# Reordering ScalarE's weight splits in the prologue and moving two feed-forward products to later slots

## What was changed

1. The second slot's weights are tile 6 (channel tile 1), 7 to 10 (`ffu` of block 0) and 11 (C). ScalarE made the high parts of 7 before the first tap, of 8 to 10 after the exponentials, of 11 between the logarithm and its exponential, and of 12 (channel tile 2) after that. Now 7 to 9 stand before the first tap, 10 between two steps of the exponentials, 11 before the logarithm, and 12 between the logarithm and its exponential.
2. `ffg` of block 2 is done in slot 6 instead of 5, `ffu` of block 2 in slot 8 instead of 6. The stream of weights follows that order.
3. In the first group VectorE makes `c_t` after the first of a tile's three later taps instead of after the third.

```diff
     first = (
         {0: ("ffg", 0, 0), 1: ("ffu", 0, 0), SUMS: ("sums", 0, 0), 3: ("ffg", 1, 0), 4: ("ffu", 1, 0),
-         6: ("ffu", 2, 0)},
-        {1: ("c", 0, 0), 4: ("cols", 0, 0), 5: ("ffg", 2, 0)})
+         8: ("ffu", 2, 0)},
+        {1: ("c", 0, 0), 4: ("cols", 0, 0), 6: ("ffg", 2, 0)})
...
                 act.activation(e_z, e_z, ACT.Exp, scale=-1.0).then_inc(pro_act, 1)
+                split_high(second_slot[4])
                 act.wait_ge(pro_act, 3)
...
                 act.activation(dt, u_z, ACT.Ln).then_inc(pro_act, 1)
-                split_high(POS[("c", 0)])
+                split_high(POS[("in", 2)])
                 act.wait_ge(pro_act, 5)
...
                     act.activation(e_z, proj[1][:, :], ACT.Copy).then_inc(dt_out, 1)
-                    split_high(second_slot[1])
+                    for j in second_slot[1:4]:
+                        split_high(j)
                     act.wait_ge(params, 4)
                     first_tap(0)
                     exponentials()
-                    for j in second_slot[2:5]:
-                        split_high(j)
+                    split_high(second_slot[5])
                     logarithms()
-                    for w in slot_weights(2):
-                        split_high(POS[w])
...
                                              op0=ALU.mult, op1=ALU.add).then_inc(taps, 1)
-                c_silu(s)
+                    if j == (0 if s < SG else K - 2):
+                        c_silu(s)
```

More of the change, by code:

```diff
@@ L553, in _ @@
             first_slot = [POS[w] for w in slot_weights(0)]
+            second_slot = [POS[w] for w in slot_weights(1)]
             for z in range(1, ST, 2):
@@ L695, in _ @@
                 if s == 0:
-                    second_slot = [POS[w] for w in slot_weights(1)]
                     split_high(second_slot[0])
```

## What the kernel has to compute

```python
xn = layernorm(x)                                   # 1024 x 512
proj = xn @ in_proj_w.T                             # gate | conv channels (x, B, C) | dt
hBC = silu(causal_conv1d(proj[channels], K=4) + conv_b)
dt = clip(softplus(dt + dt_bias), 0, 100)           # 1024 x 128 heads
A_dt = dt * -exp(A_log); A_cum = cumsum(A_dt, within chunks of 128)
Y = Y_diag(C, B, exp(segsum(A_dt)), hs * dt) + Y_off(C, states before the chunk, exp(A_cum)) + hs * D
s = groupnorm(Y * silu(gate)) * norm_w @ out_proj_w.T
f = silu(((silu(xn @ W_gate.T)) * (xn @ W_up.T)) @ W_down.T)     # F = 1376
out = x + s * f
```

## Where the time went without the edit

| what | value |
| --- | --- |
| time, median of 3 (range) | 748.08 us (746.98 to 750.04) |
| profiled execution, its own time | 747.71 us |
| its span, slowest core (all cores) | 745.8 us (741.6 to 745.8) |
| TensorE busy | 730.2 us, 98% |
| VectorE busy | 630.2 us, 85% |
| GpSimd busy | 564.3 us, 76% |
| ScalarE busy | 454.9 us, 61% |
| TensorE in the chain that ended last | 83% |
| granted TensorE clock, mean of a core | 0.995 to 0.998 |
| weight transfers (512 KB), median from issue to landing | 3.7 us |
| split into a high part on ScalarE, 128x512 | 0.62 us alone, 0.55 in a row |

### One profiled run, no edit

How to read it: one execution, slowest core, us unless ns; L and a number is a source line. 1 busy time by engine, 2 the same in 40 slices (tenths; PEclk the granted TensorE clock), 3 DMA queues, 4 the chain that set the end, 5 groups by cost and what they waited for, 6 DMA issues and landing times.

```text
span 745.8 us, 13139 instructions; the slowest of 8 cores (741.6 to 745.8 us)
## 1 busy us (share of the span) xinstructions
PE 730.2 (98%) x3752; PEld 611.6 (82%) x3752; DVE 630.2 (85%) x712; ACT 454.9 (61%) x703; POOL 564.3 (76%) x385
## 2 busy tenths in 40 slices
PE   8989899999999999999999999999999999999998
PEld 7768788788888888888888888888888888888874
DVE  5788888898898888888898888888898888888865
ACT  3765757476646676476746676467646676567630
POOL 2677677568983899668993899668993899658970
PEclk9999999999999999999999999999999999999999
DMA  6525423212330233212240233312240233322360
GB/s 165 170 75 177 146 88 107 92 58 85 108 147 29 85 115 128 98 58 86 92 163 29 85 114 109 120 56 79 92 170 29 86 103 97 144 95 82 105 208 18
DMA packets 20949, 76.31 MB, mean 102 GB/s; under 512 B 2704, under 2 KB 3344, under 8 KB 19600
## 3 DMA queue, kind: packets, MB, share of 16 engines
q1 hardware_dynamic: 19008, 65.98, 26.7%
q10 hardware_dynamic: 1872, 9.50, 3.3%
HBM read 75.15 MB, written 0.33 MB: 101 GB/s over the span
## 4 chain that ended last, share of the span: by engine, by line
PE 83%; DVE 5%; DMA 3%; issue 3%; ACT 2%; POOL 2%; ACTq 0%; DVEq 0%; SPq 0%; POOLq 0%
PE proj L1163 46%; PE bank L1152 10%; PE bank L1258 10%; PE flip L1316 7%; PE bank L1266 3%; DMA raw<-weights 2%; PE flip L1318 2%; PE proj L1178 2%; POOL w_lo L447 1%; PE bank L1163 1%; DVE u L1007 1%; ACT w_hi L551 1%; PE bank L1271 1%; DMA u<-x 1%; PE proj L1303 1%
## 5 line engine op out<-in xcount | busy, mean ns | idle before, releaser
L447 POOL TENSOR_TENSOR w_lo<-raw,w_hi 128x512 fp32r<-128x512 f32 x219 | 324.4, 1510 | 51.7 <-ACT w_hi L551 51.7
L1007 DVE SCALAR_TENSOR_TENSOR u<-proj,cv,u 128x1021 f32<-128x1021 f32 (+2 forms) x216 | 276.1, 1278 | 18.3 <-ACT u L614 2.2
L486 POOL TENSOR_TENSOR xw_lo<-xw,xw_hi 128x896 fp32r<-128x896 f32 x63 | 134.7, 2138 | 86.3 <-ACT xw_hi L678 86.3
L1163 PE MATMUL proj<-xn_hi,w_lo 128*128 128x512 f32 x568 | 156.3, 397 | 3.5 <-POOL w_lo L447 2.7
L1163 PE MATMUL proj<-xn_lo,w_hi 128*128 128x512 f32 x568 | 152.8, 391 | 0.0
L1163 PE MATMUL proj<-xn_hi,w_hi 128*128 128x512 f32 x568 | 152.4, 390 | 0.0
L551 ACT ACTIVATE w_hi<-raw 128x512 fp32r<-128x512 f32 x225 | 127.9, 621 | 38.8 <-DMA raw<-weights 36.4
L685 ACT ACTIVATE th<-u 128x1024 f32<-128x1024 f32 x72 | 76.1, 1057 | 111.7 <-DVE u L1007 111.7
L1015 DVE SCALAR_TENSOR_TENSOR u<-th,u 128x1024 f32<-128x1024 f32 x72 | 129.5, 1799 | 8.8 <-ACT th L685 8.8
L1163 PEld LDWEIGHTS proj<-xn_lo,w_hi 128*128 128x128 f32 x568 | 107.2, 189 | 22.9
L1163 PEld LDWEIGHTS proj<-xn_hi,w_hi 128*128 128x128 f32 x568 | 106.7, 188 | 22.4
(11 more groups left out here) (191 smaller groups left out, 865.8 us busy)
## 6 DMA issues: line engine op xcount, KB each, us to landing
raw<-weights SPq DMA_DIRECT2D x115, 512.0 KB, 3.7
cum_rows<-cum_heads ACTq DMA_DIRECT2D x8, 1024.0 KB, 7.7
cum_rows<-weights_out SPq DMA_DIRECT2D x2, 1024.0 KB, 6.6
u<-weights SPq DMA_DIRECT2D x2, 512.0 KB, 5.9
u<-x SPq DMA_DIRECT2D x2, 256.0 KB, 5.7
u<-x ACTq DMA_DIRECT2D x2, 256.0 KB, 6.0
th<-weights SPq DMA_DIRECT2D x1, 512.0 KB, 5.1
th<-x ACTq DMA_DIRECT2D x1, 256.0 KB, 9.5
```

The lines of the kernel that those rows point to most:

```text
L447: pool.tensor_tensor(w_lo[:, j % RING, :], raw[:, j % (2 * RAW_PAIRS), :], w_hi[:, j % RING, :].bitcast(F32), ALU.subtract).then_inc(lo_po ...
L486: pool.tensor_tensor(xw_lo[:, :, c:c + P], xw[:, t % 2, :].rearrange("p (z c) -> p z c", c=P), xw_hi[:, :, c:c + P].bitcast(F32), ALU.subt ...
L1007: dve.scalar_tensor_tensor(out=u[n % 2][:, back:S], in0=proj[n % 2][:, 0:S - back], scalar=cv[:, 5 * n + j:5 * n + j + 1], in1=u[n % 2][:, ...
L1163: last = mm(d, a[:, k, :], v[:, k, cols], start=(j == 0 and k == 0), stop=(j == 2 and k == KT - 1))
```

## Expected

The prediction took TensorE, busy for 730.2 of 745.8 us, as the bound, with only its idle time to win: 2.5 + 1.3 - 0.5 = 3.3 us, so 744.8 us, 8 times in 10 between 741.6 and 747.8.

## Timing with the edit

New time over old: 0.9916, so faster.

The changed kernel takes 741.62 us (median of 4, 740.90 to 743.87), against 748.20 us for the kernel before (median of 4): 6.6 us less, a ratio of 0.9916 with a 95% interval of 0.9891 to 0.9942. The forecast was 744.8 us.

What follows compares the result with a forecast made beforehand.

Steps and rivals of the forecast that it cites:

- the opening: Up to the first turn: earlier splits mostly remove TensorE's waits for C and slot 2 weights; 2.5 us with slot 2's end.
- the late transfer: Tiles 8 and 9, arriving near 30.3 us, start the first tap about 1.3 us later and the logarithm about 1 us.
- VectorE's steps beside GpSimd's splits: End of slot 2: with GpSimd's splits finished earlier, two steps regain some 2 us, less 1 us for the opening.
- the suffix sums: End of slot 2: GpSimd's sums, fed by step sizes, feed the product behind the first turn at 56.44 us.
- The C gating: First turn: the earlier gating no longer holds it; no separate gain given.
- Slots 5 to 8: TensorE's 2.0 us of waits for low weights at slots 6 and 7 shrink, light slot 5 helping; 1.3 us counted.
- a transfer and VectorE's low parts for slot 7: Slot 7's weights hang on these although a light slot 5 lets weights catch up; 1.3 us counted of 2.0.
- Slots 8 to 12: TensorE's 0.8 us of waits for taps grow by about 0.5 us, a loss.
- VectorE's two extra low parts: VectorE's two extra splits in slot 7 make TensorE's waits for taps grow by about 0.5 us.
- The side forecast: Whole kernel: faster by over 0.5% 0.41, within 0.5% 0.54, slower by over 0.5% 0.05.
- The way to slower: Late tap and logarithm delay suffix sums 1.3 us, contention stays, taps of slots 8 to 12 outweigh slots 6-7: 749.5 us.

## Afterwards

### Why the prediction was right in direction and half the size

**The cause of the result.** TensorE did the same work before and after (730.2 and 729.5 us busy) and lost 6 us fewer before tile 11's turn: 3.1 us in the opening, 1.7 us in slots 3 to 8 and 1.4 us in slots 8 to 13 (differences of medians over the cores; a turn of a tile is TensorE's transposition of it, two slots after its projection, and serves as the mark). In the opening its waits for weights of 0.2, 1.3 and up to 0.7 us went, and with them the lower clock behind them. With ScalarE's splits alone put back the ratio to the kernel before went from 0.9916 to 0.9959 (3.2 us, or about 2 without one long execution). With only `ffg` of block 2 put back it was 0.9948 (2.4 us). The forecast had 3.3 us in all, the measurement is 6.6 us, and the measured 741.62 us lies 0.02 us inside the range, at its lower end: that it lies inside is luck.

**The opening: forecast 2.5 us, measured 3.1 us.** The size came out near, the path did not. The prediction let the late transfer delay the first tap by 1.3 us and the logarithm by 1 us. Counted on each core from TensorE's turn of the step sizes, the first tap came 1.0 to 1.6 us later and the logarithm 0.3 to 0.9 (median 0.7), since fewer splits stood between the exponentials and the logarithm now. VectorE's steps beside GpSimd's splits were expected to shorten, and did: 2.28 to 1.22, 2.28 to 1.92, and 2.10 to 1.23 us. Two GpSimd subtractions placed beside the last of these brought it back to 2.13. The Trainium skill, "SBUF — State Buffer", section "SBUF: two separate sides", says that a VectorE operation with two SBUF inputs and a GpSimd one that reads SBUF exclude each other; the trace agrees, also in that the taps, with one input in PSUM, keep 1.28 us on average.

But the suffix sums, which GpSimd forms from the step sizes for a product on TensorE and through which the prediction let these steps act, did not hold TensorE before: on core 0 the last was ready at 52.46 us and its product started at 53.90, and on no core did TensorE wait for it. TensorE was late by its own waits and by the clock, which the prediction left out. Behind the waits all eight cores had a granted clock of 0.71 to 0.85 between 38 and 48 us, and slot 2's projection took 6.9 to 8.5 us; it takes 5.5 after. When the old order of splits was put back into the changed kernel, one core of eight had the same waits but kept its clock: its projection took 5.54 us, and its first turn came 1.2 to 2.5 us sooner than on the others. On core 0 TensorE gained 3.8 us up to the end of the projection. The suffix sums, for which it now waits 0.5 us, cut this to 3.1, and they carry the late logarithm with them: where the first tap happened to be only 0.1 us late (one core of the run with both products put back), the turn came 1.3 us sooner than the median of that run.

**The C gating: said not to hold the turn any more.** True, and the forecast gave it no price, but the change needs it. With the gating alone after the third tap again, TensorE waited 2.5 us for it, six of eight cores lost clock, and the kernel took 745.23 us, 2.6 us more by the ratios (0.9951). In the old order the gating and the exponential of the factors ended 0.1 us apart on core 0, and on six cores the turn waited for the exponential, so alone it could have brought next to nothing.

**Slots 5 to 8: forecast 1.3 us, measured 1.7 us.** The waits for low parts went, as said. The 1.7 is a mixture, though: 0.5 to 0.7 us on five cores, 1.8 to 2.9 on three. The forecast was read off core 0, and there it is 2.9. The prediction named a transfer and VectorE's low parts for slot 7; the root lay earlier. In slot 4 five weight tiles and a 1 MB load of decay rows shared the transfers, and VectorE stood idle for up to 2.7 us at a low part. With `ffg` alone back in slot 5 this stall returned on four of eight cores and cost them 1.6 to 2.0 us in slots 3 to 8; with the decay rows loaded in two parts as well it was gone on all, at 742.37 us (ratio 0.9923).

**Slots 8 to 12: forecast a loss of 0.5 us, measured a gain of 1.4 us. This is the step that failed.** The prediction counted VectorE's two extra low parts and the taps behind them, and let TensorE's waits for taps grow. They went instead. On core 0 two waits of 0.41 us in slots 11 and 12 were gone after the change, and from turn to turn these two slots became 0.66 and 0.61 us shorter, 1.3 of the 1.4 us. The reading is that they came from slot 8 being too short. The turns of tiles 6 and 7 lay 6.4 us apart, less than the 6.8 us of VectorE's taps, gating and weighting of a tile (4.05 + 1.21 + 1.5), so TensorE drew ahead and had to wait later. With 2.1 us of products put there, the distance is 8.5 us. In every kernel with `ffu` in slot 8 this stretch took 45.8 us, and with both products back it took 45.0, of which 2.1 us more work would have made 47.1.

**The side forecast.** The chance of 0.41 for faster by over 0.5% was too low, for two reasons: the clock left out, and the wrong sign in slots 8 to 12. The way to slower came true in its first step, the late tap and logarithm (0.7 us by the median), and failed in the others: contention was relieved, and slots 8 to 12 gained.

### What to carry to other kernels

Price a wait of the busiest engine with its after-effect: here waits of 1.3 to 2.5 us ahead of TensorE also cost up to 3 us of slower products (8.9 to 10.3 us instead of 7.3 from tile 0 to tile 1 on six cores). Filler work belongs where the busy engine would outrun its partner, not only where weights are at hand. When two chains end within 0.1 us of each other, shorten both in one change, since either alone shows next to nothing. And read several cores: core 0 alone would have said that the logarithm came 0.1 us late and that the middle stretch gained 2.9 us.

### What the runs showed of the hardware that was not expected

- The clock fell after short waits, and not on every core. After TensorE's single wait of 2.5 us for the C gating six of eight cores dropped to 0.75 to 0.91 between 48 and 58 us. After the changed kernel's 1.3 us at the same place one of eight did (0.83); this core's span was the longest, 740.2 us against 737.2 to 738.7.
- The same 1 MB load of the decay rows took 7.1 to 7.4 us on four cores and 10.1 to 10.3 us on the other four in one execution, and VectorE's low parts of the weights that travelled beside it were late on the latter.
- A VectorE step of 128x1024 with both inputs in SBUF took 1.2 us alone and 2.10 to 2.28 us beside GpSimd subtractions; one of 128x512 took 0.69 and 1.60 us.
